# The up product of an expert tile, moved behind the values of its step on TensorE

## The chip, the cores and the metric

One core of a Trainium2 chip runs the whole kernel. The metric is device time in microseconds (us); lower is better. All times below are us unless marked ns.

## The reference, cut to what matters

```python
xn = _layernorm(x, axis=-1)                       # x: 1 x 2048 x 128, f32
s = attention(xn)      # 16 heads of 8, causal, relative-position bias, softmax, then Wo
g = silu(experts(xn))  # router picks 2 of 16 experts per token
return x + s * g
...
h = jax.nn.silu(xf @ W1.T) * (xf @ W3.T)          # an expert: W1, W3 256 x 128, W2 128 x 256
y = h @ W2.T
yn = (y - mu) / jnp.sqrt(var + LN_EPS) * gm + bt
```

## The kernel before, in words

**Attention in 160 steps.** The heads are taken in 4 groups of 4 (G = 4). In a group the 40 steps of `STEPS` go through the pairs of a part of the queries (512 of them) and a tile of 128 keys. A step `at` is step `u = at % 40` of group `at // 40`. In a step, TensorE makes the scores of 4 heads in two pairs (`pe_scores`, L424, bf16, up to 512 columns each), VectorE adds the relative-position bias where the key tile is near the diagonal (`dve_bias`, L630), ScalarE takes the exponential of each pair (`act_step`, L548), and TensorE multiplies the probabilities with the values (`pe_pv`, L411, f32, 4 products with 16 columns of weights each, side by side in the array). The values of a step are computed one step later, behind the scores of the next step. The scores of a pair wait for the exponential of the same pair one step before, since there is one PSUM buffer for each pair; the values wait for both exponentials of their step. Where a part of the queries ends (the steps u = 16, 20, 28 and, in the next group, 0), VectorE copies the outputs from PSUM (`dve_out_copy`, L605), and two steps later TensorE turns them (`pe_out_turn`, L397) and VectorE normalises them.

**Experts between the steps.** Tokens were sorted into 48 tiles of 128 slots, one expert each. From step 22 on, every even step starts a tile: TensorE's up product (`pe_up`, L466: 4 products of 128x128 in f32, recorded as 8 matmuls), then tanh of the gate half on ScalarE (L561 in `act_between`, behind the step's two exponentials), then the gated product on VectorE (`dve_hidden`, L636 and L639, in the next step, behind its biases). Two steps after its up product the tile's down product follows (`pe_down`, L476: 2 products, 4 matmuls), then VectorE centres the tile (`dve_centre`, L644 to L648), GpSimd takes the root (L835, L838), VectorE scales (`dve_scale`, L657) and SyncE stores. So an even step has the down product of one tile and the up product of the next. Every eighth step (20, 28, 36, ... 108) TensorE also turns the slots of the next four tiles (`pe_turn`, L456), and ScalarE copies them out of PSUM (L567), behind tanh. `UP_AT`, `DOWN_AT` and `TURN_AT` hold these steps (L79 to L83).

**Next group's keys.** In steps u = 17 to 31 TensorE makes row maxima of a sample of scores for the next group (`pe_window`, L382, reduced by VectorE in L588), and in step u = 33 it turns their negatives (`pe_shift`, L390), which VectorE makes in L595 and copies in L598.

**What sets the order.** Each engine runs its instructions in the order in which the program writes them, and waits on semaphores. The order of TensorE around a step is written out in `pe_attention`: the two pairs of scores, then `pe_between(at)` with everything that the step has besides, then the values of the step before. On ScalarE the order of a step is: two exponentials (the first also waits for the values of two steps before), tanh, copy of the turned slots. On VectorE it is: biases of the step, the gated product and scaling, the output copy, reductions of the row maxima, normalising, centring.

Of the kernel before, what the change touches and what calls it, by code (L numbers as in the profile page):

```python
# [80 lines left out]
UP_AT = {TILE_STEP + TILE_EVERY * s: s for s in range(LOOP_TILES)}  # L81
# [51 lines left out]
def build(nc, x, w_t, bqk, rows, rel, router_t, experts, hot, mask, ident, tri, iota, partition, ones, out):  # L133
# [14 lines left out]
    with ctx:  # L148
# [63 lines left out]
        at = WB * WROW  # L212
# [161 lines left out]
        def pe_window(s, b, unit, uses, bank=None, banks=1):  # L374

            to = misc_ps if bank is None else ps[:, bank, :]
            nc.tensor.wait_ge(s["misc_free"], PRIME + max(uses - banks + 1, 0) if banks > 1 else PRIME + uses)
            for i in range(WT):
                for h in range(GH):
                    col = (i * GH + h) * WK  # L380
                    tok = (unit * WT + i) * P
                    last = nc.tensor.matmul(to[:, col:col + WK], aug[b][0:PROD, 0, h, tok:tok + P],  # L382
                                            aug[b][0:PROD, 1, h, P - WK:P], start=True, stop=True)
            last.then_inc(s["misc_ready"], 1)

        def pe_shift(s, g, uses):
            nc.tensor.wait_ge(s["misc_free"], PRIME + uses)
            nc.tensor.wait_ge(s["shift_ready"], 1 + 2 * g)
            apart(nc.tensor)
            nc.tensor.transpose(misc_ps[0:GH * T, 0:P], neg_max[:, :], ident_sb[:, :]).then_inc(s["misc_ready"], 1)  # L390

        def pe_out_turn(s, g, c, uses):

            nc.tensor.wait_ge(s["out_copied"], PRIME + g * C + ORDER.index(c) + 1)
            nc.tensor.wait_ge(s["misc_free"], PRIME + uses)
            for t in range(QC):
                last = nc.tensor.transpose(misc_ps[:, t * P:(t + 1) * P], o_sb[ORDER.index(c) % 2][:, t * P:(t + 1) * P],  # L397
                                           ident_sb[:, :])
            last.then_inc(s["misc_ready"], 1)

        def pe_pv(s, g, b, u, buf):

            c, j = STEPS[u]
            first = max(j, QC * c)
            col = (first - QC * c) * P
            n = CH - col
            if u in FIRST_STEP:
                nc.tensor.wait_ge(s["out_copied"], PRIME + g * C + ORDER.index(c))
            nc.tensor.wait_ge(s["probs_ready"], PRIME + g * (PAIRS * NS) + PAIRS * (u + 1))
            for h in range(GH):  # L410
                last = nc.tensor.matmul(out_ps[h * COLS:h * COLS + VW, col:CH], v_aug[b][:, j, h, :],  # L411
                                        prob[buf][:, h, 0:n], start=(u in FIRST_STEP), stop=(u in LAST_STEP),
                                        skip_group_check=True)
            last.then_inc(s["pv_done"], 1)

        def pe_scores(s, g, b, u, pair):

            c, j = STEPS[u]
            first = max(j, QC * c)
            n = (QC * (c + 1) - first) * P  # L420
            nc.tensor.wait_ge(s["probs_ready"], PRIME + g * (PAIRS * NS) + PAIRS * u + pair - ST_BUFS + 1)
            for i in range(2):
                h = 2 * pair + i
                nc.tensor.matmul(pair_ps[pair][:, i, 0:n], aug[b][:, 1, h, j * P:(j + 1) * P],  # L424
                                 aug[b][:, 0, h, first * P:first * P + n],
                                 start=True, stop=True).then_inc(s["scores_ready"], 1)

        def pe_group_ready(s, g):
            nc.tensor.wait_ge(s["aug_in"], 16 * AUG_DMAS * (g + 1))
            nc.tensor.wait_ge(s["shift_in"], 16 * (g + 1))  # L430
            nc.tensor.wait_ge(s["v_ready"], g + 1)

        def pe_to_o(s, c, uses, norms):

            nc.tensor.wait_ge(s["misc_free"], PRIME + norms + 1)
            nc.tensor.wait_ge(s["misc_free"], PRIME + uses)
            for t in range(QC):
                last = nc.tensor.transpose(misc_ps[:, t * P:(t + 1) * P], o_all[:, QC * c + t, :], ident_sb[:, :])
            last.then_inc(s["misc_ready"], 1)

        def pe_project(s, i, c, uses):

            nc.tensor.wait_ge(s["oT_ready"], i + 1)
            nc.tensor.wait_ge(s["misc_free"], PRIME + uses)
            for t in range(QC):
                to = misc_ps[:, t * P:(t + 1) * P]
                nc.tensor.matmul(to, oT[i % 2][:, t * P:(t + 1) * P], w_sb[:, 3, :], start=True, stop=False)  # L447
                last = nc.tensor.matmul(to, one_row[:, :], row_sb[:, D:2 * D], start=False, stop=True)  # L448
            last.then_inc(s["misc_ready"], 1)

        def pe_turn(m, uses):

            nc.tensor.wait_ge(slot_x_in, 16 * (m + 1))
            nc.tensor.wait_ge(att["misc_free"], PRIME + uses)
            for i in range(TB):
                last = nc.tensor.transpose(misc_ps[:, i * P:(i + 1) * P], slot_x[:, i, :], ident_sb[:, :])  # L456
            last.then_inc(att["misc_ready"], 1)

        def pe_up(s):

            nc.tensor.wait_ge(slot_xT_ready, s // TB + 1)
            nc.tensor.wait_ge(expert_in[s % WB], 16 * (s // WB + 1))
            if s:
                nc.tensor.wait_ge(hidden_ready, s)
            for f in range(2 * FF // P):
                last = nc.tensor.matmul(up_ps[:, f * P:(f + 1) * P], expert_w[s % WB][:, f * P:(f + 1) * P],  # L466
                                        slot_xT[:, s % TB, :], start=True, stop=True)
            last.then_inc(up_in_psum, 1)

        def pe_down(s):  # L470

            nc.tensor.wait_ge(hidden_ready, s + 1)
            if s:
                nc.tensor.wait_ge(y_centred_ready, s)
            for f in range(FF // P):
                last = nc.tensor.matmul(down_ps, hidden[:, f * P:(f + 1) * P],  # L476
                                        expert_w[s % WB][:, 2 * FF + f * D:2 * FF + (f + 1) * D],
                                        start=(f == 0), stop=(f == FF // P - 1))
            last.then_inc(down_in_psum, 1)

        def pe_between(at):

            g, u = divmod(at, NS)
            if g + 1 < G and u in WINDOW_AT:
                if WINDOW_AT[u] == 0:
                    nc.tensor.wait_ge(att["aug_in"], 16 * AUG_DMAS * (g + 2))
                pe_window(att, (g + 1) % 2, WINDOW_AT[u], USE["window", g + 1, WINDOW_AT[u]])
            if g + 1 < G and u == SHIFT_STEP:
                pe_shift(att, g + 1, USE["shift", g + 1])
            if at in OUT_TURN_AT:  # L490
                pe_out_turn(att, *OUT_TURN_AT[at], USE["out_turn", *OUT_TURN_AT[at]])
            if at in DOWN_AT:
                pe_down(DOWN_AT[at])
            if at in UP_AT:
                pe_up(UP_AT[at])
            if at in TURN_AT:
                pe_turn(TURN_AT[at], USE["turn", TURN_AT[at]])
            if at in TO_O_AT:
                c = TO_O_AT[at]
                pe_to_o(att, c, USE["to_o", c], USE["out_turn", G - 1, c])  # L500
            if at in PROJECT_AT:
                c = PROJECT_AT[at]
                pe_project(att, ORDER.index(c), c, USE["project", c])

        def pe_attention(s):
            pe_group_ready(s, 0)
            for at in range(G * NS):
                g, u = divmod(at, NS)
                if u == 0 and g:
                    pe_group_ready(s, g)  # L510
                for pair in range(PAIRS):
                    pe_scores(s, g, g % 2, u, pair)
                pe_between(at)
                if at:
                    pe_pv(s, (at - 1) // NS, (at - 1) // NS % 2, (at - 1) % NS, (at - 1) % P_BUFS)
            pe_pv(s, G - 1, (G - 1) % 2, NS - 1, (G * NS - 1) % P_BUFS)
            c = ORDER[-1]
            pe_out_turn(s, G - 1, c, USE["out_turn", G - 1, c])
            pe_to_o(s, c, USE["to_o", c], USE["out_turn", G - 1, c])
            pe_project(s, C - 1, c, USE["project", c])  # L520
# [762 lines left out]
```

## Time and profile before

| | |
|---|---|
| median of 3 runs | 550.3 us (548.82 to 551.12) |
| the profiled execution | 547.58 us |
| its span, first to last instruction | 545.6 us |
| TensorE matmuls (PE) busy | 443.5 us, 81% of the span |
| TensorE weight loads (PEld) busy | 204.7 us, 38% |
| ScalarE (ACT) busy | 310.1 us, 57% |
| VectorE (DVE) busy | 301.0 us, 55% |
| GpSimd (POOL) busy | 121.8 us, 22% |
| granted TensorE clock, steps of attention | 9 tenths or more |

Busy shares are means over the whole span. The stretch with expert tiles lies between about 150 and 420 us; what bounds it is read from the timeline of single steps. Matmuls are pipelined and their ends are modelled, so the distance from one product's start to the next one's start tells more than a duration; some matmul records are missing from the trace, so a product of four can show as three.

### The profile page before, as it was taken

Reading aid. Unit: us, or ns where it says so; the run is one execution under the profiler, and the core shown is the slowest. Engines: PE = TensorE matmul, PEld = TensorE weight load, DVE = VectorE, ACT = ScalarE, POOL = GpSimd, SP = SyncE. Lnnn points to the kernel's source line nnn. Section 1 sums busy time; section 2 is a strip of 40 time slices with the busy share of each in tenths; the row PEclk is TensorE's granted clock in tenths of the full one; section 3 lists DMA queues with packets and bytes.
Section 4 is the critical chain, followed back from the end, with each engine's and each line's share of the span. In section 5 each row is a group of like instructions: output and inputs, shape, how many; then the busy total and the mean of one; then the engine's idle time right before and its main releaser. Section 6 shows DMA issues by size and latency. Waiting matters only on the chain.

```text
span 545.6 us, 8782 instructions
## 1 busy us (share of the span) xinstructions
PE 443.5 (81%) x3071; PEld 204.7 (38%) x3113; DVE 301.0 (55%) x970; ACT 310.1 (57%) x410; POOL 121.8 (22%) x179
## 2 busy tenths in 40 slices
PE   0299952488999989897999899889998988779963
PEld 0149632011345444434545344435444211213521
DVE  3938338230677646638777556367776332774321
ACT  0150000388766767675766676756676778776520
POOL 2800012777001112111111111111111577200000
PEclk9996555699999999999999999999999999999975
DMA  9366640486404256982434469834230122000100
GB/s 260 86 191 197 105 69 1 153 183 148 118 6 146 96 169 141 182 172 85 150 107 129 117 150 179 182 101 140 91 127 18 35 53 54 21 0 2 38 20 24
DMA packets 40383, 57.96 MB, mean 106 GB/s; under 512 B 4551, under 2 KB 29448, under 8 KB 40328
## 3 DMA queue, kind: packets, MB, share of 16 engines
q1 hardware_dynamic: 37726, 52.97, 37.3%
q0 software_dynamic: 2048, 4.20, 2.9%
q8 instruction: 27, 0.44, 0.4%
q10 hardware_dynamic: 560, 0.17, 0.2%
q14 instruction: 22, 0.18, 0.1%
HBM read 44.65 MB, written 12.67 MB: 105 GB/s over the span
## 4 chain that ended last, share of the span: by engine, by line
PE 47%; ACT 18%; DVE 10%; issue 8%; POOL 1%; POOLq 0%; DVEq 0%; ACTq 0%
ACT work L548 18%; PE ps L411 15%; PE ps L424 14%; PE ps L466 8%; DVE ps L630 4%; PE ps L476 4%; PE ps L448 1%; PE ps L447 1%; PE ps L397 1%; DVE row_max L588 1%; DVE o_sb L605 1%; PE ps L456 1%; DVE work L657 1%; POOL y_rstd L838 1%; PE ps L382 1%
## 5 line engine op out<-in xcount | busy, mean ns | idle before, releaser
L548 ACT ACTIVATE work<-ps 128x1024 f32<-128x1024 f32 (+3 forms) x320 | 271.1, 895 | 148.1 <-DVE ps L630 77.0
L424 PE MATMUL ps<-aug 128*128 128x512 bf16 (+3 forms) x598 | 151.1, 353 | 40.5 <-ACT work L548 28.7
L411 PE MATMUL ps<-work,v_aug 128*16 128x512 f32 (+3 forms) x1280 | 149.6, 539 | 1.2 <-ACT work L548 1.2
L630 DVE TENSOR_TENSOR ps<-ps,bias_pm 128x256 f32<-128x256 f32 (+1 forms) x304 | 95.6, 376 | 95.6 <-PE ps L424 94.2
L424 PEld LDWEIGHTS ps<-aug 128*128 128x128 bf16 x640 | 42.2, 98 | 201.6 <-ACT work L548 163.1
L835 POOL TENSOR_SCALAR y_eps<-y_mv 128x1 f32<-128x1 f32 x48 | 10.6, 222 | 240.1 <-DVE y_mv L646 240.1
L466 PE MATMUL ps<-work 128*128 128x128 f32 x384 | 50.7, 275 | 0.0
L466 PEld LDWEIGHTS ps<-work 128*128 128x128 f32 x384 | 46.7, 192 | 0.0
L411 PEld LDWEIGHTS ps<-work,v_aug 128*16 128x16 f32 x1280 | 21.0, 94 | 39.1 <-issue 28.6
L965 POOL DMA_INDIRECT slots_in<-xn,slot_i x32 | 30.9, 967 | 9.8 <-issue 9.5
L605 DVE COPY o_sb<-ps 128x512 f32<-128x512 f32 x16 | 11.1, 692 | 36.1 <-PE ps L411 36.1
L476 PE MATMUL ps<-work 128*128 128x128 f32 x192 | 29.7, 278 | 0.0
L838 POOL TENSOR_TENSOR y_rstd<-y_eps,neg_half 128x1 f32<-128x1 f32 x48 | 27.2, 568 | 9.5 <-POOL y_eps L835 9.5
L476 PEld LDWEIGHTS ps<-work 128*128 128x128 f32 x192 | 26.8, 191 | 3.7 <-DVE work L639 1.1
L636 DVE SCALAR_TENSOR_TENSOR work<-work,ps 128x256 f32<-128x256 f32 x48 | 20.0, 417 | 12.9 <-ACT work L561 12.9
L382 PE MATMUL ps<-aug 72*128 72x64 bf16 x256 | 13.2, 205 | 15.8 <-DVE wrow_i L1209 14.7
L588 DVE TENSOR_REDUCE row_max<-ps 128x8 f32<-128x512 f32 x32 | 22.0, 689 | 4.8 <-PE ps L382 4.4
L993 PE MATMUL ps<-ident_sb,xn 128*128 128x128 f32 x16 | 4.6, 444 | 23.4 <-DVE xn L1114 23.4
L1079 ACT COPY v_all<-ps 128x512 f32<-128x512 f32 x4 | 2.3, 585 | 33.9 <-PE ps L1024 33.9
L644 DVE BATCH_NORM_STATS2 y_st<-ps 128x6 f32<-128x128 f32 x48 | 13.9, 290 | 13.3 <-PE ps L476 13.1
L639 DVE SCALAR_TENSOR_TENSOR work<-work,ps 128x256 f32<-128x256 f32 x48 | 20.2, 421 | 1.6
L561 ACT ACTIVATE work<-ps 128x256 f32<-128x256 f32 x48 | 18.6, 388 | 3.8 <-PE ps L466 3.3
(110 smaller groups left out, 376.6 us busy)
## 6 DMA issues: line engine op xcount, KB each, us to landing
work<-in_experts SPq DMA_DIRECT2D x48, 512.0 KB, 3.6
aug<-parts_dram SPq DMA_DIRECT2D x12, 384.0 KB
aug<-parts_dram SPq DMA_DIRECT2D x36, 128.0 KB
slots_in<-zeros SPq DMA_DIRECT2D x4, 768.0 KB, 6.9
parts_dram<-work SPq DMA_DIRECT2D x6, 512.0 KB, 3.9
work<-slots_in SPq DMA_DIRECT2D x12, 256.0 KB, 3.6
slots_out<-work SPq DMA_DIRECT2D x48, 64.0 KB, 1.5
bias_pm<-bias_dram SPq DMA_DIRECT2D x1, 2048.0 KB, 8.1
```

The source lines that it names most:

```text
L382: last = nc.tensor.matmul(to[:, col:col + WK], aug[b][0:PROD, 0, h, tok:tok + P], aug[b][0:PROD, 1, h, P - WK:P], start=True, stop=True)
L411: last = nc.tensor.matmul(out_ps[h * COLS:h * COLS + VW, col:CH], v_aug[b][:, j, h, :], prob[buf][:, h, 0:n], start=(u in FIRST_STEP), sto ...
L424: nc.tensor.matmul(pair_ps[pair][:, i, 0:n], aug[b][:, 1, h, j * P:(j + 1) * P], aug[b][:, 0, h, first * P:first * P + n], start=True, sto ...
L466: last = nc.tensor.matmul(up_ps[:, f * P:(f + 1) * P], expert_w[s % WB][:, f * P:(f + 1) * P], slot_xT[:, s % TB, :], start=True, stop=True)
L476: last = nc.tensor.matmul(down_ps, hidden[:, f * P:(f + 1) * P], expert_w[s % WB][:, 2 * FF + f * D:2 * FF + (f + 1) * D], start=(f == 0), ...
L548: nc.scalar.activation(prob[buf][:, 2 * pair:2 * pair + 2, 0:n], pair_ps[pair][:, :, 0:n], ACT.Exp).then_inc(s["probs_ready"], 1)
L588: nc.vector.reduce_max(row_max[:, :, unit * WT:(unit + 1) * WT].rearrange("p h t -> p t h"), scores.rearrange("p (t h k) -> p t h k", t=WT ...
L630: nc.vector.tensor_tensor(view, view, bias_pm[:, bass.ds(head + h, 1), first:first + n].rearrange("p h n -> p (h n)"), ALU.add).then_inc(s ...
L636: steps.did(nc.vector.scalar_tensor_tensor(out=gate, in0=gate, scalar=1.0, in1=up_ps[:, 0:FF], op0=ALU.add, op1=ALU.mult))
L639: nc.vector.scalar_tensor_tensor(out=hidden, in0=gate, scalar=0.5, in1=up_ps[:, FF:2 * FF], op0=ALU.mult, op1=ALU.mult).then_inc(hidden_re ...
L838: nc.gpsimd.tensor_tensor(y_rstd[:, s % 2:s % 2 + 1], y_eps[:, :], neg_half[:, 0:1], ALU.pow).then_inc(y_rstd_ready, 1)
L965: pool.indirect_dma_start(out=slots_in[:, :], out_offset=bass.IndirectOffsetOnAxis(ap=slot_i[:, k, t:t + 1], axis=0), in_=xn[:, t, :], in_ ...
```

## The change

In `pe_attention` the call of `pe_up` moves out of `pe_between`. It now stands behind `pe_pv`, the values of the step before. The down product, the turn of the slots and all else in `pe_between` keep their place between the scores and the values. Nothing else is edited.

```diff
@@ pe_between @@
             if at in DOWN_AT:
                 pe_down(DOWN_AT[at])
-            if at in UP_AT:
-                pe_up(UP_AT[at])
             if at in TURN_AT:
                 pe_turn(TURN_AT[at], USE["turn", TURN_AT[at]])
@@ pe_attention @@
                 pe_between(at)
                 if at:
                     pe_pv(s, (at - 1) // NS, (at - 1) // NS % 2, (at - 1) % NS, (at - 1) % P_BUFS)
+                if at in UP_AT:
+                    pe_up(UP_AT[at])
             pe_pv(s, G - 1, (G - 1) % 2, NS - 1, (G * NS - 1) % P_BUFS)
```

The lists of instructions of ScalarE, VectorE, GpSimd and SyncE are the same before and now. On TensorE, this is a step with a turn and the scores of the step behind it (step 84; `ps<-aug` are scores, `work,v_aug` values, L476 down, L466 up, L456 the turn). Before:

```order
L424 MATMUL ps<-aug 128x512 x4
L476 MATMUL ps<-work 128x128 x2
L466 MATMUL ps<-work 128x128 x4
L456 MATMUL ps<-ident_sb,work 128x128 x4
L411 MATMUL ps<-work,v_aug 16x512 x4
L424 MATMUL ps<-aug 128x512 x4
```

Now:

```order
L424 MATMUL ps<-aug 128x512 x4
L476 MATMUL ps<-work 128x128 x2
L456 MATMUL ps<-ident_sb,work 128x128 x4
L411 MATMUL ps<-work,v_aug 16x512 x4
L466 MATMUL ps<-work 128x128 x4
L424 MATMUL ps<-aug 128x512 x4
```

The turn and the values each come one place earlier, and the up product stands directly ahead of the next step's scores.

Still on TensorE, step 56, where a part of the queries ends, and the start of step 57 (L382 are the row maxima of the next group). Before:

```order
L476 MATMUL ps<-work 128x128 x2
L466 MATMUL ps<-work 128x128 x4
L411 MATMUL ps<-work,v_aug 16x512 x4
L424 MATMUL ps<-aug 128x384 x4
L382 MATMUL ps<-aug 128x64 x8
```

Now:

```order
L476 MATMUL ps<-work 128x128 x2
L411 MATMUL ps<-work,v_aug 16x512 x4
L466 MATMUL ps<-work 128x128 x4
L424 MATMUL ps<-aug 128x384 x4
L382 MATMUL ps<-aug 128x64 x8
```

The last values of the part come ahead of the up product.

## Rows read from the trace of the kernel before

**Rows 1.** The page's part 4, the chain that ended last, by engine and line.

```profile
PE 47%; ACT 18%; DVE 10%; issue 8%; POOL 1%; POOLq 0%; DVEq 0%; ACTq 0%
ACT work L548 18%; PE ps L411 15%; PE ps L424 14%; PE ps L466 8%; DVE ps L630 4%; PE ps L476 4%; PE ps L448 1%; PE ps L447 1%; PE ps L397 1%; DVE row_max L588 1%; DVE o_sb L605 1%; PE ps L456 1%; DVE work L657 1%; POOL y_rstd L838 1%; PE ps L382 1%
```

**Rows 2.** Waits of the whole span: who waited for whom, us in total, times, longest.

```profile
PE ps L397 <- DVE row_max L588: 3.8, 7, 0.9
...
ACT work L561 <- PE ps L466: 3.3, 10, 0.5
```

**Rows 3.** Timeline, steps 80 and 81: start, us, engine, line, operation [idle before, releaser].

```profile
314.87 0.61 PE L476 MATMUL ps<-work 128*128 128x128 f32 x4
...
315.21 0.97 PEld L466 LDWEIGHTS ps<-work 128*128 128x128 f32 x8
315.31 1.06 PE L466 MATMUL ps<-work 128*128 128x128 f32 x8
...
316.30 1.05 PE L411 MATMUL ps<-work,v_aug 128*16 128x512 f32 x8
316.41 0.38 ACT L561 ACTIVATE work<-ps 128x256 f32<-128x256 f32 x1 [0.20 <-PE ps L466]
317.28 0.55 PEld L424 LDWEIGHTS ps<-aug 128*128 128x128 bf16 x4 [0.85 <-issue]
317.29 1.04 PE L424 MATMUL ps<-aug 128*128 128x512 bf16 x4
...
317.93 1.94 ACT L548 ACTIVATE work<-ps 128x1024 f32<-128x1024 f32 x2 [1.14 <-PE ps L424]
```

**Rows 4.** Timeline, steps 84 to 86, a step with a turn.

```profile
327.63 0.60 PE L456 MATMUL ps<-ident_sb,work 128*128 128x128 f32 x4
...
328.17 1.05 PE L411 MATMUL ps<-work,v_aug 128*16 128x512 f32 x8
328.22 0.39 ACT L561 ACTIVATE work<-ps 128x256 f32<-128x256 f32 x1
...
328.48 0.61 ACT L567 COPY work<-ps 128x512 f32<-128x512 f32 x1
...
329.15 1.04 PE L424 MATMUL ps<-aug 128*128 128x512 bf16 x4
...
329.79 1.94 ACT L548 ACTIVATE work<-ps 128x1024 f32<-128x1024 f32 x2 [0.70 <-PE ps L424]
...
331.79 0.50 PE L424 MATMUL ps<-aug 128*128 128x384 bf16 x2 [0.19 <-ACT work L548]
```

**Rows 5.** Timeline, the output turns of steps 30 and 70, and step 69's exponentials.

```profile
173.40 0.63 PE L397 MATMUL ps<-ident_sb,o_sb 128*128 128x128 f32 x4 [0.68 <-DVE row_max L588]
...
283.79 1.94 ACT L548 ACTIVATE work<-ps 128x1024 f32<-128x1024 f32 x2 [0.29 <-PE ps L424]
...
286.70 0.63 PE L397 MATMUL ps<-ident_sb,o_sb 128*128 128x128 f32 x4 [0.31 <-DVE row_max L588]
```

**Rows 6.** Timeline, steps 72 and 73, the shift for the next group.

```profile
293.10 1.06 PE L466 MATMUL ps<-work 128*128 128x128 f32 x8
...
294.81 0.39 ACT L561 ACTIVATE work<-ps 128x256 f32<-128x256 f32 x1
...
296.58 0.27 PE L390 MATMUL ps<-ident_sb,neg_max 128*64 128x128 f32 x1 [0.47 <-issue]
```

**Rows 7.** Timeline, steps 56 and 57, where a part of the queries ends.

```profile
247.69 1.05 PE L411 MATMUL ps<-work,v_aug 128*16 128x512 f32 x8
...
248.67 0.82 PE L424 MATMUL ps<-aug 128*128 128x384 bf16 x4
248.81 0.69 DVE L605 COPY o_sb<-ps 128x512 f32<-128x512 f32 x1 [1.80 <-PE ps L411]
...
251.00 1.51 ACT L548 ACTIVATE work<-ps 128x768 f32<-128x768 f32 x2 [2.43 <-DVE ps L630]
...
251.87 0.39 PE L424 MATMUL ps<-aug 128*128 128x256 bf16 x2 [1.16 <-ACT work L548]
```

## The prediction

> **What bounds the kernel now.** I read the chain that ended last first. TensorE holds 47% of it, ScalarE 18%, VectorE 10%, and the lines named are the exponential (L548), the values (L411), the scores (L424) and the up product (L466) [rows 1]. No engine is the bound alone; the two take turns, and the timeline shows how. An even step with a tile, then the odd step behind it, make one round. In step 80 TensorE issues down at 314.87, up at 315.31, the values at 316.30 and the scores of step 81 at 317.29; the first exponential of step 81 starts at 317.93, 0.64 behind those scores [rows 3]. The two exponentials of an odd step take 1.94, and the second pair of scores of the next even step starts as they end, with TensorE idle before it: 331.79, "0.19 <-ACT" [rows 4]. Then follow down, up, values, scores again. So a round is TensorE's chain through the even step plus ScalarE's two exponentials of the odd one. Whatever delays the first exponential of an odd step is paid in full; whatever ScalarE does in the rest of the even step is free. Today tanh (L561) and, every fourth tile, the copy of the turned slots (L567) lie in that free part: in step 84 they start at 328.22 and 328.48, the copy ends 0.70 before the exponential of 329.79 [rows 4].
>
> **What the change moves.** The same 48 up products run, with the same instructions on all engines. Down, values, up takes the place of down, up, values. Nothing is queued differently on VectorE, GpSimd or SyncE; their orders stay. What moves is when three results come: the values about 0.9 earlier, the up product (hence tanh and the gated product on VectorE, L636 and L639) about 1.0 later, and the turn about 0.9 earlier.
>
> *Term 1, TensorE's own time.* Down to next scores is now 317.29 - 314.87 = 2.42 [rows 3]. In the new order: four small matmuls take 0.44 ahead of another small product (down to up [rows 3]) but 0.54 ahead of the values (turn to values, 327.63 to 328.17 [rows 4]), so down to values 0.54; the values take 0.98 to the next weight load (316.30 to 317.28 [rows 3]); up takes 0.89 to a following full-array product (up to turn [rows 4]). Together 2.41, if the first weights of up cost no more than those of the scores do now. They may: up's first matmul comes 0.10 behind its weight load (315.21, 315.31), while scores' first matmul and weight load behind the values are recorded together (317.28, 317.29) [rows 3]. So 0 to 0.10 per tile; I take the middle, 0.05. Seven tiles' rounds are set by something else (terms 3 and 5 below), so 41 x 0.05 = **+2.1** (0 to 4.1).
> The Trainium skill speaks on both ends. TensorEngine Tiling, Key Properties, says that a change of the tiling mode drains the engine; the values use 16-column strips, so up's weights could not be loaded under them, and the sum would hold the whole 4.1. TensorE: Matmul & The Clock Gate, Step-by-step, says that TensorE pulls weight loads ahead of running matmuls when they do not conflict; then it is 0. The rows stand nearer the first: up's weight load runs under down's matmuls, but no load of the scores starts under the values [rows 3].
>
> *Term 2, tanh without a turn.* Where ScalarE waits for it, tanh starts 1.10 after up's first matmul and takes 0.38 (316.41 [rows 3]), so it would end at 1.48 after up; the scores start 0.89 after up and their exponential is ready at 0.89 + 0.64 = 1.53. Hidden, by 0.05, and by more if ScalarE issues the next instruction before tanh's end as it does for the copy (0.26 after tanh's start [rows 4]). **0**, with a thin cover; a rival below prices its loss.
>
> *Term 3, the turn.* With a turn, ScalarE has tanh, then the copy, then the exponential in its order. Copy starts at 1.10 + 0.26 = 1.36 and ends 0.61 later at 1.97 [rows 4]; the next exponential also waits for the copy's own end, so it starts near 2.0 instead of 1.53: 0.5 late (0.44 from the bare sum; up to 0.7 if the copy waits for tanh's end). Eleven turns have an up product in their step. In six (steps 36, 44, 52, 76, 84, 92) the next even step starts on the exponentials, as in step 84, so 6 x 0.5 = **+3.0**. In the other five (28, 60, 68, 100, 108) a new part of the queries begins, and the turn of the outputs (L397) two steps on waits for VectorE's row_max: 0.31 in step 70 and three others, 0.68 in step 30 [rows 5]. There VectorE's chain starts with the copy of the outputs, which waits for the values and so comes about 0.9 earlier; the exponentials come 0.5 later. At step 70 both then meet where the output turn starts now, 286.7: the second exponential's end, 283.79 + 0.5 + 1.94 = 286.2, plus about 0.5 for a pair of scores (half of the 1.04 of four [rows 4]). So 0 for four and about **-0.3** for step 30, where the VectorE wait was longer.
>
> *Term 4, the shift.* Steps 33, 73 and 113 transpose neg_max on TensorE, right behind VectorE's gated product of the step before: tanh at 294.81, the transpose at 296.58 after 0.47 idle, and values and scores directly behind it [rows 6]. Tanh there is 1.71 behind up (293.10), so it has 0.61 to spare over 1.10. The new up starts 0.54 + 0.98 - 0.44 = 1.08 later, so tanh comes 1.08 - 0.61 = 0.47 later, and TensorE waits that much longer: 3 x 0.47 = **+1.4**.
>
> *Term 5, the gain.* In steps 56 and 96 VectorE copies the outputs (248.81, right behind the values of 247.69), then centres the tile, then adds the bias of step 57; ScalarE waits 2.43 for that and TensorE 1.16 behind it [rows 7]. The values start 0.90 earlier (0.54 instead of 1.43 behind down, 314.87 to 316.30 [rows 3]), the scores of step 57 (248.67) are there in time, and the whole VectorE chain moves: 2 x -0.9 = **-1.8**. At steps 40 and 80 the copy comes earlier too, but the exponentials it frees have slack: 0.
>
> **Sum:** 2.1 + 3.0 - 0.3 + 1.4 - 1.8 = **+4.4**. The profiled execution, 547.6, becomes 552.0; it lies 2.7 below the median of the runs, 550.3, so the forecast for the median is **554.7** (+0.8%). A difference under 0.5% (2.75) can't be told from none by a measurement of this kernel.
>
> **The rivals.**
> *No difference to be seen:* up's weights are loaded under the values after all, and term 1 is 0. Then 3.0 - 0.3 + 1.4 - 1.8 = +2.3, 552.6. For it: loads do run under other products' matmuls [rows 3]. Against: none starts under the values there. The second rule of the Trainium skill named above stands for this rival.
> *Faster:* the early copy of the outputs decides and the delays of terms 1, 3 and 4 are absorbed in ScalarE's and VectorE's idle time. The output turns wait 3.8 for row_max in seven places [rows 2]; two of these (the longest, 0.9, at steps 58 and 98) are already in term 5, so 1.8 + (3.8 - 1.8) = 3.8 is to be had: 546.5. It decides if ScalarE's copy of a turn costs the next exponential under 0.1 instead of 0.5. Against it: the second scores of step 86 wait on that very exponential [rows 4].
> *Much slower:* term 2's cover of 0.05 does not hold, and tanh delays the exponential in every round. Each 0.1 costs 41 x 0.1 = 4.1; at 0.15 that is +6.2, 560.9. For it: ScalarE would take tanh and the exponential back to back, which no row shows; against it: it overlaps tanh and the copy by 0.13 [rows 4].
>
> **How the numbers follow.** Forecast 0.45, no difference 0.30, much slower 0.15, faster 0.10. Slower by over 0.5%: most of the forecast's case (its own range, with term 1 from 0 to 4.1 and the turn from 0.4 to 0.7, is 552.0 to 557.9) and the third rival: 0.55; within 0.5%: 0.35; faster: 0.10. The range 548.0 to 560.0 leaves out the faster rival and the upper half of the much slower one.
>
> **What would show it.** Right: in the profile after, tanh waits for the up product nearly 48 times, now 10 times [rows 2]; in steps with a turn, tanh, copy and exponential back to back, and the scores two steps on waiting 0.5 longer for ScalarE; the transposes of neg_max idle near 0.9; ScalarE's 2.43 at step 57 down to about 1.5; weight load of up at or behind the end of the values. Wrong: down to scores unchanged at 2.42 (term 1), no more idle time of L424 behind L548 (term 3), or an exponential late in rounds without a turn (term 2).

## The result and the profile after

The changed kernel takes 557.36 us (median of 4 runs, 555.56 to 558.34) against 550.71 us for the kernel before on the same chip (4 runs, 548.82 to 552.45). The ratio is 1.0119, with a 95% interval of 1.0087 to 1.0150: slower by 6.6 us (4.8 to 8.3). The forecast was 554.7 us in a range of 548 to 560.

The profiled execution of the changed kernel took 557.50 us, with a span of 555.5. Its page, part 4:

```profile
PE 47%; ACT 21%; DVE 9%; issue 8%; ACTq 0%; DVEq 0%
ACT work L548 19%; PE ps L411 15%; PE ps L424 13%; PE ps L466 9%; DVE ps L630 4%; PE ps L476 4%; PE ps L448 1%; PE ps L447 1%; ACT work L567 1%; PE ps L397 1%; PE ps L456 1%; DVE row_max L588 1%; DVE o_sb L605 1%; PE ps L382 1%; DVE work L657 0%
```

Against the chain of before [rows 1], ScalarE rises from 18% to 21%, the up product (L466) from 8% to 9%, and the copy of the turned slots (L567), which was not among the lines listed there, holds 1%. The waits of the whole span, after (who waits for whom, us in total, times, longest):

```profile
ACT work L561 <- PE ps L466: 54.3, 48, 1.8
...
PEld ps L466 <- issue: 36.6, 48, 0.9
...
PE ps L424 <- ACT work L548: 28.1, 72, 1.2
...
ACT work L548 <- ACT work L567: 2.1, 12, 0.2
PE ps L397 <- DVE row_max L588: 1.8, 2, 0.9
```

Tanh (L561) now waits for the up product in all 48 tiles (10 times before), and the output turn (L397) waits for VectorE in 2 places instead of 7 [rows 2]. The weight loads of the up product stand idle before every tile, 36.6 us in all; before, none did.

**A table of rounds.** A round goes from one down product's start to the next one's, and the two profiles can be laid beside each other round by round. The first down product starts at 156.72 before and 158.43 after, the tail behind the last is 123.4 in both, and between them lie 47 rounds: 265.46 us before, 273.67 after, **+8.2**. That is the change. The granted clock of TensorE, averaged over this stretch, is 1.00 (its level of 2.4 GHz) in both profiles, so the 8.2 is not the clock's; ahead of the stretch it is 0.80 in both, behind it 0.91 in both. The 1.7 at the front holds a single up product that moved (step 22) and is not read as an effect of it: in the two profiles of experiment 3, where that product stands in its old place, the first down product starts at 158.19 and 157.64. Means by kind of round (the step is the one in which the round's first down product stands), with the four kernels of the experiments that the text below leans on:

| rounds | count | before | after | copy first | old place in 14 | ends only | mixed |
|---|---|---|---|---|---|---|---|
| plain | 29 | 5.42 | 5.51 | 5.51 | 5.51 | 5.42 | 5.13 |
| with a turn (36, 44, 52, 76, 84, 92) | 6 | 5.79 | 6.48 | 5.88 | 5.79 | 5.79 | 5.45 |
| turn, and a part of the queries begins (28, 60, 68, 100, 108) | 5 | 6.30 | 6.58 | 5.98 | 6.30 | 6.30 | 6.07 |
| ahead of the shift (32, 72, 112) | 3 | 5.77 | 6.32 | 6.32 | 5.77 | 5.77 | 5.91 |
| a part ends (56, 96) | 2 | 8.09 | 7.21 | 7.20 | 7.21 | 7.21 | 7.21 |
| 58, 98 | 2 | 4.32 | 4.41 | 4.41 | 4.40 | 4.32 | 4.32 |
| **all, against before** | 47 | | **+8.2** | +1.6 | +1.0 | -1.75 | -12.8 |

The 8.2 lies near the upper end of the timed interval. Runs also differ by the mean clock that TensorE was granted, and their times go with it, so a profile and a median need not agree: the runs of the kernel before at a mean clock of 0.920 took 549.4 on average (7 runs), those of the changed kernel at 0.921 took 557.7 (3 runs), +8.3; other runs of before, at 0.911, took 552 to 553.

**A plain round.** Timeline of the changed kernel, step 80 and the scores of step 81, which answers to [rows 3] (start, us, engine, line, operation, idle before and releaser):

```profile
321.77 0.61 PE L476 MATMUL ps<-work 128*128 128x128 f32 x4
...
322.31 1.05 PE L411 MATMUL ps<-work,v_aug 128*16 128x512 f32 x8
...
323.29 0.97 PEld L466 LDWEIGHTS ps<-work 128*128 128x128 f32 x8 [0.85 <-issue]
323.29 1.16 PE L466 MATMUL ps<-work 128*128 128x128 f32 x8
...
324.29 1.03 PE L424 MATMUL ps<-aug 128*128 128x512 bf16 x4
...
324.49 0.38 ACT L561 ACTIVATE work<-ps 128x256 f32<-128x256 f32 x1 [1.38 <-PE ps L466]
...
324.92 1.94 ACT L548 ACTIVATE work<-ps 128x1024 f32<-128x1024 f32 x2
```

Down to scores is 2.52 instead of 2.42. Down to values is 0.54 and values to up 0.98, as forecast; up to scores is 1.00, where a full-array product stands 0.89 behind the up product of before (the turn of step 84, 327.63 [rows 4]; first line below). The 0.10 lies in the up product's first matmul: 48 of its 384 matmuls, one for each tile, take 0.38 after, and none takes over 0.28 before. The other two lines are those of L466 before and after (shortest, median and longest matmul in ns).

```profile
326.74 1.06 PE L466 MATMUL ps<-work 128*128 128x128 f32 x8
...
L466 PE MATMUL ps<-work x384: 274/275/276, 151.7 to 418.2; 128*128 128x128 f32 x192
...
L466 PE MATMUL ps<-work x384: 275/275/377, 154.4 to 429.2; 128*128 128x128 f32 x192
```

Tanh starts 1.20 behind up, and the exponential follows it 0.43 later, 0.63 behind its scores (0.64 before): it is not late.

**A round with a turn.** The same view of step 84 to 86, which answers to [rows 4]:

```profile
335.33 1.16 PE L466 MATMUL ps<-work 128*128 128x128 f32 x8
...
336.33 1.03 PE L424 MATMUL ps<-aug 128*128 128x512 bf16 x4
336.53 0.38 ACT L561 ACTIVATE work<-ps 128x256 f32<-128x256 f32 x1 [1.12 <-PE ps L466]
336.81 0.58 ACT L567 COPY work<-ps 128x512 f32<-128x512 f32 x1
...
337.56 1.94 ACT L548 ACTIVATE work<-ps 128x1024 f32<-128x1024 f32 x2 [0.17 <-ACT work L567]
...
338.64 0.50 PE L424 MATMUL ps<-aug 128*128 128x384 bf16 x2 [0.30 <-ACT work L548]
...
339.56 0.50 PE L424 MATMUL ps<-aug 128*128 128x384 bf16 x2 [0.42 <-ACT work L548]
```

Tanh, copy and exponential stand one behind the other, and the exponential starts 1.23 behind its scores instead of 0.64: 0.6 late. The scores two steps on pay it: they stand idle 0.30 and 0.42 for ScalarE, where before it was 0.19 [rows 4]. Over the whole span these waits do not grow (28.1 after, 28.7 before), though the forecast had named that as a sign against its term 3. The total hides the rounds: in the six with a turn the waits grow by 3.7, and elsewhere they fall by 4.3, of which 2.0 lie in the two rounds where a part ends.

**Where a part begins, the shift, and where a part ends.** The same view of steps 60 and 61, then of step 73 [rows 6], and of steps 56 and 57 [rows 7]:

```profile
262.99 0.61 PE L476 MATMUL ps<-work 128*128 128x128 f32 x4
263.00 0.69 DVE L588 TENSOR_REDUCE row_max<-ps 128x8 f32<-128x512 f32 x1
...
263.83 0.63 PE L456 MATMUL ps<-ident_sb,work 128*128 128x128 f32 x4 [0.23 <-DVE row_max L588]
```

```profile
300.86 0.38 ACT L561 ACTIVATE work<-ps 128x256 f32<-128x256 f32 x1 [0.44 <-PE ps L466]
...
302.62 0.27 PE L390 MATMUL ps<-ident_sb,neg_max 128*64 128x128 f32 x1 [0.93 <-issue]
```

```profile
251.92 1.05 PE L411 MATMUL ps<-work,v_aug 128*16 128x512 f32 x8
...
253.04 0.69 DVE L605 COPY o_sb<-ps 128x512 f32<-128x512 f32 x1 [0.91 <-PE ps L411]
...
254.10 0.38 ACT L561 ACTIVATE work<-ps 128x256 f32<-128x256 f32 x1 [0.68 <-PE ps L466]
...
255.24 1.51 ACT L548 ACTIVATE work<-ps 128x768 f32<-128x768 f32 x2 [0.76 <-DVE ps L630]
...
256.11 0.39 PE L424 MATMUL ps<-aug 128*128 128x256 bf16 x2 [0.18 <-ACT work L548]
```

In step 60 the turn comes one up product earlier and meets VectorE's reduction, which still reads the bank that the turn writes: it starts 0.84 behind down. In step 68, where no reduction is in the way, it starts 0.45 behind (286.14, 286.59). In step 73 the transpose stands idle 0.93 instead of 0.47. In step 57 the exponential waits 0.76 for VectorE instead of 2.43, but tanh now stands inside that stretch with 0.68 of idle time ahead of it: ScalarE is idle 1.44 there, close to the 1.5 of the forecast. The scores wait 0.18 instead of 1.16.

### The profile page after: what moved, and what is told of

It reads as the page before. It is cut to its first block, busy times and chain, and to the rows that moved or that the text cites. A ratio compares the mean times of both kernels' runs of the same rounds, so it can differ in the third digit from the quotient of the medians.

```text
span 555.5 us, 8824 instructions
## 1 busy us (share of the span) xinstructions
PE 457.5 (82%) x3113; PEld 208.5 (38%) x3113; DVE 302.7 (54%) x970; ACT 312.4 (56%) x410; POOL 121.8 (22%) x179
## 4 chain that ended last, share of the span: by engine, by line
PE 47%; ACT 21%; DVE 9%; issue 8%; ACTq 0%; DVEq 0%
ACT work L548 19%; PE ps L411 15%; PE ps L424 13%; PE ps L466 9%; DVE ps L630 4%; PE ps L476 4%; PE ps L448 1%; PE ps L447 1%; ACT work L567 1%; PE ps L397 1%; PE ps L456 1%; DVE row_max L588 1%; DVE o_sb L605 1%; PE ps L382 1%; DVE work L657 0%
## 5 line engine op out<-in xcount | busy, mean ns | idle before, releaser
L424 PE MATMUL ps<-aug 128*128 128x512 bf16 (+3 forms) x640 | 160.4, 356 | 35.4 <-ACT work L548 28.1
L630 DVE TENSOR_TENSOR ps<-ps,bias_pm 128x256 f32<-128x256 f32 (+1 forms) x304 | 96.8, 378 | 85.3 <-PE ps L424 84.3
L424 PEld LDWEIGHTS ps<-aug 128*128 128x128 bf16 x640 | 46.3, 98 | 169.4 <-ACT work L548 145.3
L466 PEld LDWEIGHTS ps<-work 128*128 128x128 f32 x384 | 46.5, 191 | 36.6 <-issue 36.6
L466 PE MATMUL ps<-work 128*128 128x128 f32 x384 | 55.6, 288 | 0.0
L561 ACT ACTIVATE work<-ps 128x256 f32<-128x256 f32 x48 | 18.4, 384 | 54.3 <-PE ps L466 54.3
L476 PE MATMUL ps<-work 128*128 128x128 f32 x192 | 29.7, 277 | 0.0
L476 PEld LDWEIGHTS ps<-work 128*128 128x128 f32 x192 | 26.8, 191 | 3.7 <-DVE work L639 1.0
L382 PE MATMUL ps<-aug 72*128 72x64 bf16 x256 | 13.2, 205 | 16.5 <-DVE wrow_i L1209 14.7
L382 PEld LDWEIGHTS ps<-aug 72*128 72x128 bf16 x256 | 11.4, 106 | 22.9 <-DVE wrow_i L1209 15.2
```

Source lines behind the costliest of these rows:

```text
L630: nc.vector.tensor_tensor(view, view, bias_pm[:, bass.ds(head + h, 1), first:first + n].rearrange("p h n -> p (h n)"), ALU.add).then_inc(s ...
```

## The experiments

Each expectation was on record before its kernel ran. All of them are read by the stage, from the first down product to the last, and by the table of rounds.

**1. ScalarE copies the turned slots ahead of tanh**, with two buffers for them, so that the copy no longer waits for the last up product that reads the old slots. Against the changed kernel:

```diff
@@ act_between @@
-            if at in UP_AT:
-                nc.scalar.wait_ge(up_in_psum, UP_AT[at] + 1)
-                nc.scalar.activation(gate, up_ps[:, 0:FF], ACT.Tanh, scale=0.5)...
             if at in TURN_AT:
...
-                if m:
-                    nc.scalar.wait_ge(up_in_psum, TB * m)
-                nc.scalar.copy(slot_xT[:, :, :]...
+                if m > 1:
+                    nc.scalar.wait_ge(up_in_psum, TB * (m - 1))
+                nc.scalar.copy(slot_xT[m % 2][:, :, :]...
...
+            if at in UP_AT:
+                nc.scalar.wait_ge(up_in_psum, UP_AT[at] + 1)
+                nc.scalar.activation(gate, up_ps[:, 0:FF], ACT.Tanh, scale=0.5)...
```

> The changed order, with two buffers for the turned slots, so that ScalarE copies them ahead of tanh instead of behind it. Theory (three terms: TensorE 0.10 per tile, the copy in front of the exponential 0.6 in six rounds, the shift 0.46 three times, less 1.8 at steps 56 and 96): the copy falls into ScalarE's idle time, the exponentials behind a turn start 0.63 behind their scores as all others, and 3.5 come back: about 3.1 above before. Rival one (TensorE's weight loads cost 0.14 in every tile and are the whole loss): nothing comes back, 6.6 above before. Rival two (the copy costs 0.6 in all eleven turns and is the whole loss): all comes back, level with before.

Measured: 549.38 us (12 runs), ratio 0.9989 (0.9966 to 1.0012) to the kernel before. The stage is 1.6 above before, so 6.6 of the 8.2 are gone. The timed difference, -0.6 (-1.9 to +0.7), lies below that; at a mean clock of 0.920 alone the runs take 551.6 (5 runs) beside the 549.4 of before, +2.1. Timeline of ScalarE, step 84 of this kernel:

```profile
331.30 0.59 ACT L564 COPY work<-ps 128x512 f32<-128x512 f32 x1
332.53 0.38 ACT L569 ACTIVATE work<-ps 128x256 f32<-128x256 f32 x1 [0.64 <-PE ps L466]
332.96 1.94 ACT L548 ACTIVATE work<-ps 128x1024 f32<-128x1024 f32 x2
```

The copy lies in ScalarE's idle time ahead of tanh, and the exponential is 0.43 behind tanh, as in a plain round. The six rounds with a turn give back 0.60 each, to the last one alike; the plain rounds, the shift and the ends of parts stay where the change put them. More came back than I had expected, and the third line of the table shows where: the five rounds in which a part begins give back 0.60 each as well, and 28, 68 and 108 then lie 0.8, 0.4 and 0.4 *below* before. So the copy costs 0.60 in all eleven rounds, 6.6 us; three of them (28, 68 and 108) hid it or most of it behind a gain. Rival two was right about the eleven turns, and wrong that they are the whole loss: TensorE's 0.09 and the shift remain. It is the place of the copy that counts and not the second buffer, since in the changed kernel the copy started 0.28 behind tanh's start (336.81 above), as soon as a second tanh does there (experiment 6).

**2. The old place in 14 rounds**: the up products of the 11 steps with a turn and of the 3 ahead of the shift go back into `pe_between`, the other 34 stay behind the values. Against the kernel before:

```diff
+BEHIND = [at for at in UP_AT if at not in TURN_AT and at % NS != SHIFT_STEP - 1]
@@ pe_between @@
-            if at in UP_AT:
+            if at in UP_AT and not at in BEHIND:
                 pe_up(UP_AT[at])
@@ pe_attention @@
                     pe_pv(s, ...
+                if at in UP_AT and at in BEHIND:
+                    pe_up(UP_AT[at])
```

> The up product stands behind the values in 34 steps and in its old place in the eleven steps with a turn and in steps 32, 72 and 112, which come ahead of a shift. Theory: what stays is 0.10 for each of the 34 less the steps not on the path (about 3.0), less 1.8 at steps 56 and 96: 1.2 above before; the transposes of neg_max idle 0.47 again. Rival one: 34 x 0.14 = 4.7 above before. Rival two: 1.8 below before.

Measured: 549.89 us (12 runs), ratio 0.9983 (0.9957 to 1.0010); the stage is 1.0 above before, where I had expected 1.2. The timed difference, -0.9 (-2.4 to +0.6), again lies below the stage's; at a mean clock of 0.920 the runs take 550.0 (4 runs), +0.6. Each of the 14 rounds is back at its time of before to 0.01, each of the 31 that still differ and are no end of a part holds +0.08 to 0.10, and 56 and 96 keep -0.89. In this kernel the parts add up without touching one another.

**3. The new place only where a part of the queries ends** (steps 56 and 96): the same edit with `BEHIND = (NS + 16, 2 * NS + 16)`.

> The up product stands behind the values at steps 56 and 96 alone, where a part of the queries ends and VectorE waits for the values. Theory: each gives back 0.9, 1.8 below before; ScalarE's wait for VectorE in step 57 falls from 2.43 to about 1.5. Rival: the VectorE chain meets another wait in step 57 or 58 and the time is level with before.

Measured: 546.37 us (6 runs), ratio 0.9923 (0.9893 to 0.9954); run again, 546.62 us (12 runs), 0.9939 (0.9912 to 0.9966).

> The up product behind the values at steps 56 and 96 alone, a second time beside other kernels. If the stretch with tiles is all that changes, 1.8 below before; if the first time's 4.4 hold, something outside of that stretch changed too.

In both profiles the stage is 1.7 shorter than before, all of it in these two rounds. The timed differences (by the ratios), -4.2 and -3.4, are larger than that, and their intervals end at -2.5 and -1.9. Runs at a mean granted clock of 0.920 alone give 547.5 (3 runs) and 547.7 (2 runs) beside the 549.4 of before: -1.9 and -1.7, as in the stage. This kernel ran at 0.919 or more in 17 of its 18 runs, the kernel before at 0.917 or less in about two thirds. That the rest of the timed difference is this, and no second gain, is argued from the clocks and not shown; the stage itself has a granted clock of 1.00 in both kernels' profiles.

**4. The up product between the two score pairs of the next step**, tanh between that step's two exponentials, and the copy of a turn directly behind the exponentials, two buffers as in the first experiment. Against the kernel before, without the lines for the two buffers, the copy's wait, and tanh's old place in `act_between`:

```diff
@@ pe_between @@
-            if at in UP_AT:
-                pe_up(UP_AT[at])
...
@@ pe_attention @@
                     pe_scores(s, g, g % 2, u, pair)
+                    if pair == 0 and at - 1 in UP_AT:
+                        pe_up(UP_AT[at - 1])
@@ act_step, behind the exponential of a pair @@
+                if pair == 0 and tanh is not None:
+                    nc.scalar.wait_ge(up_in_psum, tanh + 1)
+                    nc.scalar.activation(gate, up_ps[:, 0:FF], ACT.Tanh, scale=0.5)...
...
```

> The up product stands between the first and the second pair of scores of the next step, tanh between the two exponentials, the copy of the turned slots behind the exponentials of the turn's step (two buffers). Theory: up's weights load under the scores, so the 0.10 per tile is gone, and the first exponential of the odd step starts one up product earlier, which tanh in front of the second takes back in part; TensorE becomes the bound of a round at about 0.2 to 0.3 less per tile, 8 to 12 below before. Rival: tanh and the later second pair of scores delay the second exponential by as much as the first gains, and the time is level with before or some us above it.

Measured: 542.12 us (6 runs), ratio 0.9852 (0.9822 to 0.9881), 8.2 us faster than before by the ratio; the stage is 7.8 shorter, at the lower end of the 8 to 12 that I had expected. Timeline of this kernel at a step with a tile:

```profile
283.94 0.61 PE L476 MATMUL ps<-work 128*128 128x128 f32 x4
...
284.48 1.05 PE L411 MATMUL ps<-work,v_aug 128*16 128x512 f32 x8
285.46 0.11 PEld L424 LDWEIGHTS ps<-aug 128*128 128x128 bf16 x2 [0.85 <-ACT work L548]
285.46 0.60 PE L424 MATMUL ps<-aug 128*128 128x512 bf16 x2
285.69 1.08 PEld L466 LDWEIGHTS ps<-work 128*128 128x128 f32 x8
285.90 1.05 PE L466 MATMUL ps<-work 128*128 128x128 f32 x8
286.10 1.02 ACT L548 ACTIVATE work<-ps 128x1024 f32<-128x1024 f32 x1 [0.47 <-PE ps L424]
...
286.80 0.59 PE L424 MATMUL ps<-aug 128*128 128x512 bf16 x2
...
287.02 0.38 ACT L552 ACTIVATE work<-ps 128x256 f32<-128x256 f32 x1
...
287.43 1.02 ACT L548 ACTIVATE work<-ps 128x1024 f32<-128x1024 f32 x1
```

Down to the second pair of scores is 2.86 (283.94 to 286.80), as before (2.85) and 0.10 less than in the changed kernel (2.96). The up product's weight load now lies under the first scores, with no idle time of its own: the 0.10 belongs to the load behind the values. The larger gain is another. The first exponential runs beside the up product and starts 2.16 behind down instead of 3.06 [rows 3]; tanh fits between it and the second, which waits for its own scores alone. So the second exponential starts 2.86 + 0.63 = 3.49 behind down. Before, it stood behind the first, at 3.06 + 0.92 = 3.98 (0.92 from one start to the next instruction's, as here from 286.10 to 287.02). The difference, 0.49, is what a round gains whose next step waits for ScalarE (0.49 in 14 rounds). The other plain rounds gain 0.30 at most; what bounds them no run shows. The kernel loses in 32, 72 and 112, +1.05 each, since tanh and with it neg_max come later still (the transposes stand idle 1.50 instead of 0.47), and 1.50 in round 58, of which the last section tells.

**5 and 6. A second tanh in every tile**, into a scratch buffer and read by nobody, in the kernel before and in the changed one. This prices the cover of the forecast's term 2. In both:

```diff
                 nc.scalar.wait_ge(up_in_psum, UP_AT[at] + 1)
+                nc.scalar.activation(scratch, up_ps[:, 0:FF], ACT.Tanh, scale=0.5)
                 nc.scalar.activation(gate, up_ps[:, 0:FF], ACT.Tanh, scale=0.5)...
```

> The kernel before with tanh computed twice (the first into a spare buffer), 48 more ScalarE instructions of 0.38. Theory: in the old order tanh lies in ScalarE's idle time behind the exponentials of the even step, so the second one is free but for the steps with a turn where a part of the queries begins (0.3 idle): 0 to 1 above before. Rival: ScalarE's work counts wherever it stands: 10 to 15 above before.

> The changed kernel with tanh computed twice. Theory: the changed order has used up the whole cover, tanh's end and the next exponential's scores now meet, so the second tanh delays the exponential of the odd step in every round that rests on it (about 35 of 47) by 0.26 to 0.43: 9 to 15 above the changed kernel, 16 to 22 above before. Rival: there is still cover: within 3 of the changed kernel.

Measured: 551.61 us (10 runs), ratio 1.0031 (0.9994 to 1.0067), in the order of before, somewhat above what I expected; 566.67 us (4 runs), 1.0289 (1.0234 to 1.0344), in the new one, 9.3 above the changed kernel. ScalarE's timeline in the second, a plain step and one with a turn:

```profile
336.58 0.38 ACT L562 ACTIVATE work<-ps 128x256 f32<-128x256 f32 x1 [1.49 <-PE ps L467]
336.86 0.38 ACT L563 ACTIVATE work<-ps 128x256 f32<-128x256 f32 x1
337.12 1.95 ACT L549 ACTIVATE work<-ps 128x1024 f32<-128x1024 f32 x2
...
342.72 0.38 ACT L562 ACTIVATE work<-ps 128x256 f32<-128x256 f32 x1 [1.24 <-PE ps L467]
343.00 0.38 ACT L563 ACTIVATE work<-ps 128x256 f32<-128x256 f32 x1
343.26 0.59 ACT L569 COPY work<-ps 128x512 f32<-128x512 f32 x1
344.02 1.94 ACT L549 ACTIVATE work<-ps 128x1024 f32<-128x1024 f32 x2 [0.17 <-ACT work L569]
```

In the old order a second tanh costs a plain round nothing (0.00) and a shift 0.28; the rest of that stage's +4.1 lies in rounds 56, 58 and 98 and is told of below. The five rounds in which a part begins, where I had expected the cost, pay nothing (0.00). In the new order a second tanh puts 0.28 on ScalarE's chain; a round with a turn pays 0.28, a plain round only 0.12. So in the changed kernel a plain round had 0.16 of cover left, and a round with a turn none. The timed total of the second, 9.3, is at the lower end of the 9 to 15 that I had expected; the stage grew by 8.4, of which 1.4 lie in one round (38) and are told of below. That the cover was used up, as I had expected, holds for the rounds with a turn alone.

**7. Each up product where its round is shortest**: behind the values at u = 16, in its old place at u = 18, 26 and 32, between the score pairs elsewhere, with the copy directly behind the exponentials. Against experiment 4:

```diff
+EARLY = [at for at in UP_AT if at % NS in (18, 26, SHIFT_STEP - 1)]
+BEHIND = [at for at in UP_AT if at % NS == 16]
+PAIRED = {at: s for at, s in UP_AT.items() if at not in EARLY + BEHIND}
...
```

> The place of the up product is chosen per step: behind the values at steps 56 and 96, in the old place at u = 18, 26 and 32, and else between the two pairs of scores of the next step with tanh between its exponentials. Theory: each round keeps what it took at its best place, in the stretch with tiles 13 to 14 below before, so near 0.975 of before. Rival: the rounds are not independent, and what is gained in one is waited for in the next: no better than with all of them between the scores (8 to 9 below before).

Measured: 537.30 us (6 runs, 534.67 to 538.06), ratio 0.9747 (0.9704 to 0.9790): 13.5 us below the median of the kernel before (550.81, 23 runs) and 20 below that of the changed one. The stage is 12.8 shorter; I had expected 13 to 14, and the best of the three places in each round by itself adds up to 14.0. So the rounds are not quite independent: 28, 68 and 108 take 6.04 here against 5.81 in experiment 4, more than the 0.09 that the old place saves in the round before each of them, and 32, 72 and 112 take 0.13 more than before. Its page, part 4:

```profile
PE 53%; ACT 13%; DVE 10%; issue 8%; ACTq 0%; DVEq 0%
```

ScalarE's share of the chain falls from 18% [rows 1] to 13%. Of the three places tried, the one behind the values gives the shortest round in two of 47.

## Why the prediction was right, and where it was not

The sign, the range and the order of size came out; the sum was 4.4, the stage shows 8.2. That is above even the upper end of the sum's own range (7.6, which gave 557.9). That the median, 557.36, still lies in it has some luck in it: the timed difference, 6.6, is smaller than the stage's.

- **Term 1, TensorE's own time: size off.** I took 0.05, the middle of 0 to 0.10, in 41 rounds. It is 0.09, and in 45 rounds, all but the two of term 5: +4.1 instead of +2.1. In the rounds of terms 3 and 4 it comes on top of what I counted there. The rows had pointed there: no load of the scores starts under the values [rows 3]. After, every load of the up product is idle 0.85 ahead of its start, it starts with the product that it serves, and that first matmul takes 0.38 instead of 0.28. The rule of TensorEngine Tiling, Key Properties (the Trainium skill), that a change of the tiling mode drains the engine, agrees with these rows. TensorE: Matmul & The Clock Gate, Step-by-step (the Trainium skill), says that weight loads are pulled ahead of running matmuls where they do not conflict. The fourth experiment agrees with that, since the load (285.69) runs under the first scores; behind the values no run shows a load pulled ahead. With it the rival "no difference" falls.
- **Term 2, tanh without a turn: right.** The exponential follows its scores after 0.63 (0.64 before). The cover was not 0.05 but 0.16: ScalarE could start the next instruction 0.27 behind tanh's start (343.00 to 343.26 in the doubled tanh), at 1.20 + 0.27 = 1.47 behind up, and the scores are ready for their exponential at 1.00 + 0.63 = 1.63. With it "much slower" falls.
- **Term 3, the turn: right in its six rounds, with 0.60 for 0.5** (+3.6 for +3.0). Copy starts 1.48 behind up, not 1.36, and takes 0.58; 0.17 more pass between its end and the exponential, which so starts at 2.23 behind up instead of 1.63.
- **Term 3, where a part begins: the step that failed.** I let the gain of VectorE's earlier chain and the delay of the exponential meet at zero, with -0.3 for step 28. Apart from term 1 the five rounds measure -0.28 (28), +0.52 (60), +0.11 (68), +0.51 (100) and +0.09 (108), together +0.9 instead of -0.3. Three were right to about 0.1. The first experiment takes them apart: the copy costs +0.60 in each; VectorE's gain is -0.49 in 68 and 108 and -0.87 in 28; and in 60 and 100 there is a wait that I had not looked for, +0.39, as the turn comes up against the reduction in its bank (0.84 behind down instead of 0.45), which leaves -0.47 for VectorE's gain there. The copy ahead of tanh leaves that wait in place (0.5 in 2 times there), and those two rounds then stand at before's time.
- **Term 4, the shift: right**, 0.46 beyond term 1 for 0.47, three times. In the second experiment it is gone with the old place.
- **Term 5, the gain: right**, -0.89 for -0.9, twice, and alone in the third experiment.

The sum by the rounds: 4.1 + 3.6 + 0.9 + 1.4 - 1.8 = 8.2, the whole of the stage. Of the 3.8 that the forecast lacked, 2.0 is term 1, 0.6 the size of the turn and 1.2 the rounds in which a part begins. The rival "faster" named a gain that exists: 0.4 to 0.8 below before in three rounds, once the copy is out of the way. Its own condition (a copy that costs the exponential under 0.1) did not hold, since the copy costs 0.60; and where it does hold, in the first experiment, the stage is still 1.6 above before, as terms 1 and 4 are not absorbed.

## What to carry to other kernels

Where two engines take turns, a product belongs where its consumer finds that engine idle: price a move by what stands behind its results on the *other* engine, round by round, and not by the time of the product itself. A rule of placement for all steps averages over rounds with different limits; here the new place gains 0.9 in two rounds, costs 0.1 in most and 0.7 in six, while a third place, between the score pairs, was worth 8.2 us, and choosing among the three by kind of round 13.5. Measure such a choice as a whole, since a round's time also hangs on the place taken in the round before. And when an instruction moves up its queue, look at what it now reaches too early: the turn of step 60 ran into a reader of its own bank.

## What the runs showed of the hardware

- A first f32 weight load of 128x128 that stands behind products with 16 columns of weights costs 0.09 to 0.10 us, in all 48 tiles of the changed kernel. The bf16 load of the scores in the same place starts with its product too (285.46 for both above) and shows no such delay: the four products take 1.04 behind the values (317.29 [rows 3]) and 1.03 behind the up product (324.29 above). Why the two differ, no run shows.
- ScalarE starts the next instruction 0.26 to 0.28 after the start of a tanh that takes 0.38, be it a tanh, a copy or an exponential, where nothing else holds it. An exponential that waits for the copy directly ahead of it on its own engine starts 0.17 after the copy's end (12 times, 2.1 in all).
- The granted clock of TensorE fell to 0.50, its level of 1.2 GHz, in single stretches of some kernels. In the fourth experiment the output turn of step 58 had waited 1.24 us for VectorE (249.99); the windows of that stretch (us, busy time and count of PE, PEld, DVE, ACT and POOL, granted clock, DMA share, GB/s):

```profile
248.00:252.00 4.00, 2.40 (x18) 1.20 (x18) 3.90 (x16) 1.50 (x3) 0.00 (x0) 0.85 0.34 95
252.00:253.50 1.50, 1.50 (x10) 0.97 (x7) 1.17 (x5) 0.10 (x1) 0.77 (x2) 0.50 0.35 139
253.50:256.00 2.50, 2.34 (x26) 1.70 (x27) 1.32 (x5) 1.05 (x3) 0.02 (x1) 0.86 0.00 0
```

The up product took 1.82 there instead of 1.05, and the round 5.81 where its twin at step 98 took 4.34. The kernel before with a second tanh lost 0.37, 1.27 and 1.55 in rounds 56, 58 and 98, with 0.54 to 0.61 granted from 255 to 259 and from 371 to 375, and the changed kernel with a second tanh 1.4 in round 38, at 0.50. The mean clock of a run, which goes with its time in the result above, need not come from such stretches: in the profiles of the kernel before and of the changed one the tiles' rounds have 1.00 throughout, and the mean of 0.92 comes from ahead of them and behind them. No run tells why one round is hit and its twin is not.
